# Second LayerNorm by token halves, with the out-projection's first half finished ahead and GpSimd's weight splits held back

### What does this kernel compute?

```python
yg = y * silu(z)                                             # 1024 channels
yn = yg * rsqrt(mean(yg * yg, axis=-1) + EPS) * norm_weight
x = x + yn @ out_proj_w.T                                    # out-projection, 1024 -> 512

def _layernorm(x):                                           # the second LayerNorm works on this x
    return (x - mean(x)) / sqrt(var(x) + 1e-5)

h = fwht(_layernorm(x) * SU_ug) / 64                         # feed-forward block, 512 -> 2048 -> 512
h = silu(h @ W_gate.T * s_gate) * (h @ W_up.T * s_up)
x = x + fwht(h * SU_dp) / 64 @ W_down.T * s_down
```

### Which lines change?

The out-projection does tiles 0 to 3 for both halves as before, then tiles 4 to 7 for the first half, then tiles 4 to 7 for the second. The column sum for the gate's root now stands ahead of the first half's last tile. VectorE scales, takes statistics of and normalizes the first half, then the second, in that order; it adds the epsilon itself, and GpSimd takes one root for each half. The first half's transposes no longer wait for the second half. GpSimd's weight splits wait until both halves are normalized.

```diff
 GpSimd
-            pool.wait_ge(var_ready, OT)
-            nc.gpsimd.tensor_scalar(ve[:], mv[:, :, 1], EPS, None, ALU.add).then_inc(root_step, 1)
-            pool.wait_ge(root_step, 1)
-            nc.gpsimd.tensor_tensor(rs[:], ve[:], neg_half[:], ALU.pow).then_inc(rs_ready, 1)
+            for i in range(OT):
+                pool.wait_ge(root_step, i + 1)
+                nc.gpsimd.tensor_tensor(rs[:, i:i + 1], ve[:, i:i + 1], neg_half[:, i:i + 1], ALU.pow).then_inc(rs_ready, 1)
+            pool.wait_ge(xn_done, OT)
             for e in range(NI):
                 low_weights(e)
 ScalarE, high_down(0)
-                    act.wait_ge(out_done, TI)
+                    act.wait_ge(out_done, TI - YR + OT)
 VectorE
-            dve.wait_ge(out_done, TI)
             dve.wait_ge(g_rs_done, 1)
             dve.wait_ge(x1_in, 16)
-            for i in range(OT):
+
+            def norm(i):
+                dve.wait_ge(out_done, TI - YR + 1 + i)
                 nc.vector.scalar_tensor_tensor(x1[:, i, :], o_ps[i][:], g_rs[:, i:i + 1], x1[:, i, :], ALU.mult, ALU.add)\
                     .then_inc(x1_done, 1)
-            for i in range(OT):
                 dve.wait_ge(x1_done, i + 1)
-                chain.inc(nc.vector.bn_stats(stats[:, i, :], x1[:, i, :]))
-            for i in range(OT):
-                chain.wait(dve, OT - 1 - i)
+                chain.link(dve, nc.vector.bn_stats(stats[:, i, :], x1[:, i, :]))
                 nc.vector.bn_aggr(mv[:, i, :], stats[:, i, :]).then_inc(var_ready, 1)
-            dve.wait_ge(rs_ready, 1)
-            dve.wait_ge(var_ready, OT)
-            for i in range(OT):
+                dve.wait_ge(var_ready, i + 1)
+                nc.vector.tensor_scalar(ve[:, i:i + 1], mv[:, i, 1:2], EPS, None, ALU.add).then_inc(root_step, 1)
+
+            def apply(i):
+                dve.wait_ge(rs_ready, i + 1)
+                dve.wait_ge(var_ready, i + 1)
                 nc.vector.tensor_scalar(xn[:, i, :], x1[:, i, :], mv[:, i, 0:1], rs[:, i:i + 1], ALU.subtract, ALU.mult)\
                     .then_inc(xn_done, 1)
+
+            norm(0)
+            apply(0)
+            norm(1)
+            apply(1)
 TensorE (out_half is out_tile for one half i)
-            for t in range(TI):
-                if t == TI - 1:
...
-                out_tile(t)
-            pe.wait_ge(xn_done, OT)
-            for k in range(KD):
-                for i in range(OT):
+            def transpose_half(i):
+                pe.wait_ge(xn_done, i + 1)
+                for k in range(KD):
                     c0 = k % 2 * OWN + i * P
                     ins = nc.tensor.transpose(xt_ps[k // 2][:, c0:c0 + P], xn[:, i, k * P:(k + 1) * P], ident[:])
-                if k % 2:
-                    ins.then_inc(xnt_ps, 1)
+                    if i == OT - 1 and k % 2:
+                        ins.then_inc(xnt_ps, 1)
+
+            for t in range(TI - YR):
+                for i in range(OT):
+                    ins = out_half(t, i)
+                ins.then_inc(out_done, 1)
+            for i in range(OT):
+                for t in range(TI - YR, TI):
+                    if i == 0 and t == TI - 1:
+
+                        pe.wait_ge(ones_set, 2)
+                        pe.wait_ge(sq_summed, TI)
+                        for h in range(OT):
+                            ins = nc.tensor.matmul(n_ps[:, h:h + 1], sqa[:, h * P:(h + 1) * P], ones[:], start=True, stop=True)
+                        ins.then_inc(norm_ps, 1)
+                    ins = out_half(t, i)
+                ins.then_inc(out_done, 1)
+            for i in range(OT):
+                transpose_half(i)
```

More of the change, by code:

```diff
@@ L1590, in _, with out_half @@
         def _(pe):
-            def out_tile(t):
+            def out_half(t, i):
                 wo_hi, wo_lo = (w[:, out_slot(t)].rearrange("p k m -> p (k m)") for w in (w_hi, w_lo))
                 pe.wait_ge(lo_done, t + 1)
-                for i in range(OT):
[L1595 to L1600, removed]
@@ L1602, in _ @@
-            for t in range(TI):
-                if t == TI - 1:
[L1605 to L1609, removed]
-                out_tile(t)
-            pe.wait_ge(xn_done, OT)
-            for k in range(KD):
-                for i in range(OT):
+                tok = slice(i * P, (i + 1) * P)
@@ L1614, in _ @@
+                hi, lo = yg_hi[:, t % YR, tok], yg_lo[:, t % YR, tok]
+                nc.tensor.matmul(o_ps[i][:], hi, wo_hi, start=(t == 0), stop=False)
+                nc.tensor.matmul(o_ps[i][:], hi, wo_lo, start=False, stop=False)
+                return nc.tensor.matmul(o_ps[i][:], lo, wo_hi, start=False, stop=(t == TI - 1))
+            def transpose_half(i):
+                pe.wait_ge(xn_done, i + 1)
+                for k in range(KD):
                     c0 = k % 2 * OWN + i * P
                     ins = nc.tensor.transpose(xt_ps[k // 2][:, c0:c0 + P], xn[:, i, k * P:(k + 1) * P], ident[:])
-                if k % 2:
-                    ins.then_inc(xnt_ps, 1)
+                    if i == OT - 1 and k % 2:
+                        ins.then_inc(xnt_ps, 1)
```

### What did one profiled run look like?

One profiled execution on the slowest core, in us unless ns is written; L12 is line 12 of the kernel. 1 busy time (PEld: TensorE's weight loads), 2 busy tenths in 40 slices (PEclk: granted clock), 3 DMA queues, 4 the chain that ended last, 5 costly groups with the idle time before them and its releaser, 6 DMA issues. The chain is left out here.

```text
span 394.2 us, 5883 instructions; the slowest of 8 cores (387.8 to 394.2 us)
## 1 busy us (share of the span) xinstructions
PE 334.0 (85%) x2060; PEld 271.6 (69%) x2060; DVE 272.3 (69%) x461; ACT 198.1 (50%) x368; POOL 149.7 (38%) x203
## 2 busy tenths in 40 slices
PE   1568799999999999999858699757593799999994
PEld 1457577777777677777746597444572689999993
DVE  2479986899699956994996732999765446444324
ACT  2355555458534665348732737443052276566531
POOL 3357253103321203103843724755104058555640
PEclk9969999999999999999996879878588699999999
DMA  7993340070020304208300133000085126553201
GB/s 196 320 315 123 107 85 1 0 229 38 1 108 9 99 0 153 63 0 88 127 0 0 23 106 123 6 2 2 2 252 201 53 81 222 179 164 127 59 0 53
DMA packets 19716, 36.65 MB, mean 93 GB/s; under 512 B 4456, under 2 KB 6248, under 8 KB 18664
## 3 DMA queue, kind: packets, MB, share of 16 engines
q1 hardware_dynamic: 17288, 34.42, 27.4%
q0 software_dynamic: 2400, 1.87, 3.5%
HBM read 32.67 MB, written 4.92 MB: 95 GB/s over the span
## 5 line engine op out<-in xcount | busy, mean ns | idle before, releaser
L1068 PE MATMUL pj<-xt_hi,w_hi 128*128 128x256 f32 (+4 forms) x240 | 92.5, 386 | 14.3 <-ACT dt_heads L665 6.7
L1070 PE MATMUL pj<-xt_hi,w_lo 128*128 128x256 f32 (+4 forms) x240 | 83.3, 347 | 0.0
L1069 PE MATMUL pj<-xt_lo,w_hi 128*128 128x256 f32 (+4 forms) x240 | 83.2, 347 | 0.0
L1068 PEld LDWEIGHTS pj<-xt_hi,w_hi 128*128 128x128 f32 (+1 forms) x240 | 47.1, 196 | 24.4 <-issue 14.9
L627 ACT ACTIVATE raw<-pj 128x512 f32<-128x512 f32 (+1 forms) x46 | 23.4, 509 | 61.0 <-PE pj L1070 60.8
L1069 PEld LDWEIGHTS pj<-xt_lo,w_hi 128*128 128x128 f32 (+1 forms) x240 | 47.3, 197 | 8.7 <-issue 4.2
L1070 PEld LDWEIGHTS pj<-xt_hi,w_lo 128*128 128x128 f32 (+1 forms) x240 | 47.1, 196 | 5.8
L839 DVE SCALAR_TENSOR_TENSOR even_blocks<-raw,scan_vectors,even_blocks 128x256 f32<-128x256 f32 (+1 forms) x84 | 47.4, 625 | 0.2
L472 POOL COPY halo<-raw 128x3 f32<-128x3 f32 x46 | 12.5, 273 | 75.1 <-ACT odd_blocks L628 46.3
L839 DVE SCALAR_TENSOR_TENSOR odd_blocks<-raw,scan_vectors,odd_blocks 128x512 f32<-128x512 f32 x54 | 38.4, 771 | 0.6 <-ACT odd_blocks L628 0.5
L1640 PE MATMUL gu_ps<-xt_hi,gu_w_hi 128*128 128x256 f32 x128 | 36.3, 283 | 0.9 <-DVE xt_lo L1564 0.9
(11 more groups left out here) (232 smaller groups left out, 746.0 us busy)
## 6 DMA issues: line engine op xcount, KB each, us to landing
gu_w_raw<-in_w_gate SPq DMA_DIRECT2D x16, 256.0 KB, 3.1
gu_w_raw<-in_w_up SPq DMA_DIRECT2D x16, 256.0 KB, 4.0
dn_w_raw<-rotated_dram SPq DMA_DIRECT2D x16, 256.0 KB, 2.7
u_tiles<-in_u SPq DMA_DIRECT2D x3, 1024.0 KB, 10.7
odd_blocks<-in_w_in SPq DMA_DIRECT2D x10, 256.0 KB, 9.9
z<-in_w_down SPq DMA_DIRECT2D x2, 1024.0 KB, 10.1
rotated_dram<-z SPq DMA_DIRECT2D x2, 1024.0 KB, 6.3
odd_blocks<-in_w_out SPq DMA_DIRECT2D x2, 1024.0 KB, 8.3
```

The costliest lines, as they stand in the source:

```text
L1068: nc.tensor.matmul(dst, w_hi[:, n, k, 0:m], hi[:, k], start=(k == 0), stop=False)
L1069: nc.tensor.matmul(dst, w_hi[:, n, k, 0:m], lo[:, k], start=False, stop=False)
L1070: ins = nc.tensor.matmul(dst, w_lo[:, n, k, 0:m], hi[:, k], start=False, stop=(k == KD - 1))
```

### How long did it take before?

| what | value |
|---|---|
| time, median of 3 runs | 401.11 us (397.61 to 411.41) |
| the profiled execution | 395.99 us; span of its slowest core 394.2 us |
| granted TensorE clock, means of the cores | 0.926 to 0.939 |
| busy: TensorE, VectorE, ScalarE, GpSimd | 85%, 69%, 50%, 38% |
| out-projection | 285.9 to 299.2 us; in its second part a product starts every 0.23 us |
| last product of the out-projection to first transpose | 299.2 to 306.15 us |
| first product of the feed-forward loop | 316.54 us |

### What was predicted before the run?

The prediction took a serial chain, not an engine's throughput, to bound the kernel where the change acts. It saved 2.8 us less 0.3 us, 401.1 - 2.5 = 398.6 us, and forecast 398.3 us, between 394.5 and 402.0 us.

### Did it help?

Faster: a run takes 1.3% less time than it did.

| | before | changed |
|---|---|---|
| time, median of 4 runs | 400.78 us (397.61 to 411.41) | 395.44 us (393.86 to 396.60) |
| ratio, 95% interval | | 0.9871 (0.9829 to 0.9913) |
| the profiled execution | 395.99 us, slowest core 394.2 us | 394.89 us, slowest core 392.7 us |
| first out-projection product | 285.92 us | 284.57 us |
| from it to the first Hadamard product | 24.14 us | 20.76 us |

The kernel is faster by 1.3%: 0.0129 of 400.8 us is 5.2 us, and the interval reaches from 3.5 to 6.9 us. In the traces the stage that was changed is 3.38 us shorter. That its first product comes 1.35 us earlier has nothing to do with the change: it lies ahead of it, and over the cores of the kernel before that product starts anywhere from 279.5 to 285.9 us. On all eight cores the first Hadamard product comes 24.1 to 24.3 us after the first out-projection product before and 20.6 to 20.8 us after.

The account below looks back on a forecast made before the run.

Parts of the forecast that it names:

- The kernel is bound there by a serial chain, and what leaves the chain leaves the time: From the last out-projection product, near 299.2 us, to 306.1 us TensorE waits for VectorE, GpSimd and VectorE again.
- The normalizations lose 2.0 us to the splits: Two normalizations beside GpSimd's weight splits: 2.89 us, expected about 0.85 us with the splits held back, a gain of 2.0 us.
- The first half starts near 11.3 us and takes 3.3 us to its end, the second follows: Normalization by halves: first half from near 297.2 to 300.5 us, second ends near 303.8 us, 2.3 us earlier than before.
- Two transposes instead of four save half of 1.13 us: Transposes ahead of ScalarE: two instead of four save about half of 1.13 us.
- The held-back splits cost 0.3 us further on: From 303.8 us GpSimd's splits meet VectorE's own first split and low parts, at a cost of 0.3 us.
- The sum of 2.5 us: Whole change: 2.8 us saved, 0.3 us against it for the held-back splits; 401.1 - 2.5 = 398.6 us.
- The loop passes the gain on: Feed-forward loop behind the changed stage: bound by TensorE, it should pass the rest of the gain on, under 1%.

### Why was the prediction right in direction and small in size?

The main cause of the measured gain is a shorter chain between the out-projection and the Hadamard product: the stage from the first product of the one to the first of the other takes 20.76 us instead of 24.14, with the same gain within 0.2 us on every core of the two profiled executions. It has two parts, and each was run alone. Holding back GpSimd's splits, with both halves still normalized together, takes 1.8 us off the stage; working by halves, without the hold, takes off 2.5 us. Together they save 3.4 us and not 4.3, because the halves alone already take the first normalization out of the splits' way. Either part alone loses some of this behind the stage, where the Hadamard products then ran longer at the lower granted clock: 1.1 us of the hold and 1.5 us of the halves arrived at the loop, against 3.4 us of both.

Step by step, with the first out-projection product as zero:

- *The kernel is bound there by a serial chain, and what leaves the chain leaves the time.* Right for this change: the stretch behind, from the first Hadamard product to the loop's first product, took 6.48 us before and 6.49 after, so in these two executions the whole gain arrived at the loop. The step has a gap, though. With the hold alone that stretch took 7.1 us, with the halves alone 7.4, because TensorE's granted clock stayed at 0.50 for 4.9 and 5.5 us of it instead of 2.8 and 2.9. The prediction had no term for the clock; that it cost the full change nothing was luck, though a second execution of the changed kernel repeats it (6.5 to 6.6 us on the four cores whose loop ran at 1.00).
- *The normalizations lose 2.0 us to the splits.* Nearly right: 2.89 us became 1.00 us with the hold alone, and the two take 1.10 us in the changed kernel, where I had expected 0.85. The Trainium skill, "SBUF — State Buffer", section "Who interferes with whom", says that VectorE and GpSimd share a pair of ports that is locked for a whole instruction, so that the later one waits where the VectorE operation is of a kind that uses the pair. The trace agrees: with the halves but without the hold, the second normalization started 0.07 us behind a split and took 1.48 us, while the first, with GpSimd quiet, took 0.55.
- *The first half starts near 11.3 us and takes 3.3 us to its end, the second follows.* The start was right (11.20 us), although the 2.06 us from the column sum to the first scaling, taken from the kernel before, were misread: there that scaling waited for the last product and not for the gate's root. Behind the moved column sum it came after 1.95 us. The term for one half was too large: 3.09 us, because a root of one column took 0.55 us and I had used the 0.71 us of two, and because the hand-overs took about 0.2 us and not 0.4; a normalization of 0.55 us instead of 0.42 took part of that back. With two such halves in a row the second was normalized at 17.30 us and not at 17.9.
- *Two transposes instead of four save half of 1.13 us.* Nearly: 0.43 us.
- *The held-back splits cost 0.3 us further on.* This failed. VectorE's own split started first and took its usual 0.68 us; GpSimd's started 0.17 us behind it and took 1.65 us against 1.27 for its next. The hold did not only move the collision, it turned it over: GpSimd's split is now the longer one, and nothing on the path waits for it, as the loop's first product comes 8 us later.
- *The sum of 2.5 us.* The mis-sized terms are the chain of one half and the collision behind it: the stage gained 3.38 us, 0.9 more than the sum, of which about 0.6 lie in the halves' chain and 0.3 in the collision that did not come. The forecast of 398.3 us also stood 0.3 us below its own sum of 398.6, without a term for it.
- *The loop passes the gain on.* This treated the loop's length as fixed, and it is not. With the unchanged kernel run again, it took 77.7 us on two cores and 86.0 to 86.2 us on six in one execution, at a granted clock of 1.00 or 0.81. In the changed kernel's own profile the clock cost the slowest core 3.2 us.

The measured 5.2 us (3.5 to 6.9) are more than the 3.4 us that the traces show in the stage. The rest, about 1.8 us, is in no term of the sum and not shown to come from the change; that 395.4 us still lay between 394.5 and 402.0 owes as much to the width of that range as to the working. The lower end of the interval nearly meets the stage's gain, and the loop alone differs between executions by more than that. On a second chip, where the profiles showed cores at 0.81 in every kernel, the medians differ by 4.4 us.

### What carries over to other kernels?

In a serial stretch where one engine hands to another, cut the data in two and let the first part go ahead under the last dense stage; price each part by its own chain, root and hand-overs included, and see whether the serving engine or the dense stage ends later. Work that is off the path can still hold up the path: here GpSimd's splits made two normalizations take 2.89 us instead of 1.00. Make such work wait for a signal from the operation it would block, so that the critical engine starts first. Judge a change of a few microseconds by the stage between two events in the trace, core by core, since the clock of an untouched stage can differ by more than the gain; then read the next untouched stretch too, to see whether the gain got through.

### What did the runs show of the hardware?

The loop's granted clock has a level of 0.81 that holds on some cores and not on others: in one execution of the kernel before cores 0 and 1 stayed at 1.00 and cores 2 to 7 at 0.81; with the hold alone cores 2, 3, 6 and 7 stayed at 1.00, with the halves alone cores 0, 1, 4 and 5. The products of the loop's first kind took 283 ns at the median at 1.00 and 304 ns at 0.81, and started every 120 and 133 ns; the loop took 77.7 and 86.1 us. A clock lower by 19% thus cost this loop 11%. The Trainium skill, "TensorE: Matmul & The Clock Gate", section "Seeing it yourself", tells of a current limit that takes a whole die to 13/16 once a third core on it starts dense matmuls; 13/16 is the level measured here, but these runs show it on pairs of cores (0 and 1, 2 and 3, 4 and 5, 6 and 7), and in the first profile of the kernel before all eight cores ran the loop at 1.00.

Of VectorE and GpSimd the one that started later lost, whichever it was: VectorE's 128x512 subtraction took 0.68 us when it started 0.17 us ahead of GpSimd's, which then took 1.65 us instead of 1.27, and 1.75 us when it came 0.25 us behind one.
